# Side-by-side value products for two more heads, and a new order at the end of the feed-forward stage

**Profiler page.** One profiled execution on the slowest core, in us unless ns is written; L12 is line 12 of the kernel. 1 busy time (PEld: TensorE's weight loads), 2 busy tenths in 40 slices (PEclk: granted clock), 3 DMA queues, 4 the chain that ended last, 5 costly groups with the idle time before them and its releaser, 6 DMA issues.

```text
span 331.5 us, 5192 instructions
## 1 busy us (share of the span) xinstructions
PE 317.1 (96%) x1866; PEld 293.4 (89%) x1866; DVE 260.7 (79%) x454; ACT 172.6 (52%) x284; POOL 171.1 (52%) x177
## 2 busy tenths in 40 slices
PE   4899999999999999999999999999999999999992
PEld 3799998888999999999999999999997878888760
DVE  4999999878477777956999377989889853768686
ACT  2834553242333345554333688988999753414620
POOL 5695686767677575700088546544977450200004
PEclk9999999999999999999999999999999999999998
DMA  7879545684937658497333452233235100000005
GB/s 261 307 249 350 217 128 190 150 298 77 316 116 166 240 149 240 117 341 262 124 127 125 128 179 71 73 113 111 87 90 175 65 0 2 0 0 1 2 2 190
DMA packets 28312, 48.37 MB, mean 146 GB/s; under 512 B 13712, under 2 KB 18688, under 8 KB 28288
## 3 DMA queue, kind: packets, MB, share of 16 engines
q1 hardware_dynamic: 23984, 40.92, 38.7%
q10 hardware_dynamic: 2096, 4.72, 4.5%
q0 software_dynamic: 2208, 2.42, 2.7%
HBM read 38.58 MB, written 3.96 MB: 128 GB/s over the span
## 4 chain that ended last, share of the span: by engine, by line
PE 86%; DVE 8%; ACT 3%; issue 1%; DMA 1%; DVEq 0%; ACTq 0%
PE psum L516 23%; PE psum L517 23%; PE psum L518 23%; PE psum L646 5%; PE psum L621 2%; PE psum L620 2%; DVE pT_lo L1263 2%; PE psum L661 1%; PE psum L660 1%; PE psum L787 1%; DVE probs L1135 1%; PE psum L811 1%; ACT probs L907 1%; DVE ffn_out L1437 1%; DMA rows<-x_rows 1%
## 5 line engine op out<-in xcount | busy, mean ns | idle before, releaser
L841 ACT ACTIVATE w_hi<-raw 128x1024 fp32r<-128x1024 f32 x56 | 58.6, 1055 | 17.7 <-PE psum L518 15.8
L458 POOL DMA_INDIRECT layer<-staged x48 | 53.1, 1105 | 26.0 <-DMA layer<-staged 9.9
L422 POOL TENSOR_TENSOR w_lo<-raw,w_hi 128x1024 fp32r<-128x1024 f32 x20 | 50.4, 2528 | 29.1 <-ACT w_hi L841 27.5
L518 PE MATMUL psum<-xT_hi,w_lo 128*128 128x384 f32 x184 | 61.8, 336 | 0.0
L516 PE MATMUL psum<-xT_hi,w_hi 128*128 128x384 f32 x184 | 61.8, 336 | 0.0
L517 PE MATMUL psum<-xT_lo,w_hi 128*128 128x384 f32 x184 | 61.8, 336 | 0.0
L1041 DVE TENSOR_TENSOR w_lo<-raw,w_hi 128x1024 fp32r<-128x1024 f32 x36 | 45.9, 1278 | 7.1 <-ACT w_hi L841 6.8
L484 POOL TENSOR_SCALAR probs<-probs,row_inv 128x384 f32<-128x384 f32 x48 | 27.3, 585 | 33.4 <-DVE row_inv L1142 33.4
L894 ACT ACTIVATE yT_hi<-psum,bias 128x384 fp32r<-128x384 f32 x24 | 14.0, 581 | 57.0 <-PE psum L518 54.8
L516 PE MATMUL psum<-yT_hi,w_hi 128*128 128x384 f32 x128 | 43.1, 337 | 0.0
L518 PE MATMUL psum<-yT_hi,w_lo 128*128 128x384 f32 x128 | 43.0, 336 | 0.0
(11 more groups left out here) (186 smaller groups left out, 675.9 us busy)
## 6 DMA issues: line engine op xcount, KB each, us to landing
raw<-weights SPq DMA_DIRECT2D x56, 512.0 KB, 4.3
ffn_raw<-w_gate_up ACTq DMA_DIRECT2D x6, 512.0 KB, 4.9
layer<-picked SPq DMA_DIRECT2D x3, 576.0 KB, 8.1
rows<-x_rows SPq DMA_DIRECT2D x3, 512.0 KB, 4.0
k_hi<-k_hi SPq DMA_DIRECT2D x16, 96.0 KB, 2.2
k_lo<-k_lo SPq DMA_DIRECT2D x16, 96.0 KB, 2.1
ffn_raw<-w_down ACTq DMA_DIRECT2D x4, 352.0 KB, 6.0
out_rows<-rows SPq DMA_DIRECT2D x5, 256.0 KB, 2.0
```

The costliest lines, as they stand in the source:

```text
L422: pool.tensor_tensor(w_lo[:, r, :], raw[r][:], w_hi[:, r, :].bitcast(F32), ALU.subtract) \
L458: pool.indirect_dma_start(layers[g], bass.IndirectOffsetOnAxis(ap=staged[b][:, 0, g:g + 1], axis=0), staged[b][:, 1, g:g + 1], None).then_ ...
L518: return pe.matmul(out_ap, a_lo, b_hi, start=False, stop=last)
L841: act.activation(w_hi[:, r, :], raw[r][:], ACT.Copy).then_inc(hi_split, 1)
```

**Timings so far.**

| what | value |
|---|---|
| time, median of 3 runs (lowest, highest) | 333.24 us (333.12, 333.67) |
| the profiled execution's own time, and its span | 333.24 us, 331.5 us |
| PE busy, share of the span | 317.1 us, 96% |
| VectorE busy, share of the span | 260.7 us, 79% |
| PE in the chain that ended last, share of the span | 86% |
| PE busy from 270.0 to 277.0 us | 7.00 of 7.00 us |
| PE busy from 318.8 to 320.0 us; granted clock | 0.83 of 1.20 us; 1.00 |
| granted clock of every stretch read from 255.0 to 326.0 us | 1.00 |

**Task.**

```python
def _act_fake_quant(x, clip_factor):
    scale = jax.nn.sigmoid(clip_factor) * jnp.max(jnp.abs(x)) / QMAX
    return jnp.clip(_ste_round(x / scale), -QMAX - 1.0, QMAX) * scale
...
scores = jnp.einsum('hnd,hmd->hnm', q2, k2) * scale + mask[None]
attn = jax.nn.softmax(scores, axis=-1)
out = jnp.einsum('hnm,hmd->hnd', attn, v2)
out = out.transpose(1, 0, 2).reshape(N, OUT_F)
return out @ wo.T + bo
...
xq = _act_fake_quant(x, clip_x[0])
gate = jnp.einsum('bsh,ih->bsi', xq, _weight_fake_quant(w_gate))
up = jnp.einsum('bsh,ih->bsi', xq, _weight_fake_quant(w_up))
h = _act_fake_quant(jax.nn.silu(gate) * up, clip_down[0])
return jnp.einsum('bsi,hi->bsh', h, _weight_fake_quant(w_down))
...
x = x + _L0_gnn_ref(_layernorm(x, axis=-1), ...)
x = x + _L0_ffn_ref(_layernorm(x, axis=-1)[None], ...)[0]
```

**Modification.** Heads 14 and 15 join `SIDE_BY_SIDE`. VectorE takes the third gate ahead of the first up. TensorE makes the second half of `spread_scales` and one `keep_warm` matmul after `spread_top(1)`; the two and nine `keep_warm` matmuls of before are gone. `hidden` of the first 128 rows is rounded and clipped in two pieces (tile 0, then tiles 1 and 2), and down's first matmul waits for the first piece alone. ScalarE rounds the third 128 rows too, which VectorE did before.

```diff
--- before.py
+++ after.py
@@ -273,7 +273,7 @@
             return sum(2 if kind == "gate_up" else 4 for kind, _ in FFN_JOBS[:j + 1])
 
 
-        SIDE_BY_SIDE = range(11)
+        SIDE_BY_SIDE = (*range(11), HEADS - 2, HEADS - 1)
 
         def by_head(ap):
 
@@ -813,21 +813,23 @@
                 mm.then_inc(ups_done, 1)
             pe.wait_ge(diagonals_ready, KT)
             spread_scales(0)
-            spread_scales(1)
-            pe.wait_ge(gates_used, 2)
-            keep_warm(2, GATE_UP_BANKS[0][1])
             top_as_row(1)
             spread_top(1)
-            keep_warm(9, GATE_UP_BANKS[0][1])
-
+            spread_scales(1)
+            keep_warm(1, GATE_UP_BANKS[0][1])
+
+            def down(m, h, t):
+                w = min(P, I - t * P)
+                return pe.matmul(bank[2 * m + h], hqT[0:w, t, m * P:(m + 1) * P],
+                                 downT[0:w, t, h * HALF:(h + 1) * HALF], start=(t == 0), stop=(t == IT - 1))
+
+            pe.wait_ge(hq_ready, 1)
+            down(0, 0, 0)
             for m in range(NT):
+                pe.wait_ge(hq_ready, m + 2)
                 for h in range(2):
-                    for t in range(IT):
-                        if h == 0 and t == 0:
-                            pe.wait_ge(hq_ready, m + 1)
-                        w = min(P, I - t * P)
-                        mm = pe.matmul(bank[2 * m + h], hqT[0:w, t, m * P:(m + 1) * P],
-                                       downT[0:w, t, h * HALF:(h + 1) * HALF], start=(t == 0), stop=(t == IT - 1))
+                    for t in range(m == 0 and h == 0, IT):
+                        mm = down(m, h, t)
                     mm.then_inc(down_done, 1)
 
         @block.scalar
@@ -1013,8 +1015,9 @@
             take_spread(0)
 
             act.wait_ge(quant_ready, 2)
-            act.activation(hidden_i[:, :, P:2 * P], hidden[:, :, P:2 * P], ACT.Identity, scale=top[:, 7:8]) \
-                .then_inc(hidden_rounded, 1)
+            for m in range(1, NT):
+                s = slice(m * P, (m + 1) * P)
+                act.activation(hidden_i[:, :, s], hidden[:, :, s], ACT.Identity, scale=top[:, 7:8]).then_inc(hidden_rounded, 1)
             take_spread(1)
 
             act.wait_ge(out_second, NT + 1)
@@ -1406,8 +1409,8 @@
 
             gates(0)
             gates(1)
+            gates(2)
             ups(0)
-            gates(2)
             largest(0)
             ups(1)
             largest(1)
@@ -1418,13 +1421,13 @@
             dve.tensor_reduce(top[:, 1:2], top[:, 10:10 + len(UPS)], AX.X, ALU.max).then_inc(top_ready, 1)
             top_of_row(1)
             scale_from_top(1)
-            for m in range(NT):
+            for m, tiles in ((0, slice(0, 1)), (0, slice(1, IT)), (1, slice(0, IT)), (2, slice(0, IT))):
                 s = slice(m * P, (m + 1) * P)
-                if m == 1:
-                    dve.wait_ge(hidden_rounded, 1)
+                if m:
+                    dve.wait_ge(hidden_rounded, m)
                 else:
-                    step(dve.tensor_scalar(hidden_i[:, :, s], hidden[:, :, s], top[:, 7:8], None, ALU.mult))
-                clip_rounded(hqT[:, :, s], hidden_i[:, :, s]).then_inc(hq_ready, 1)
+                    step(dve.tensor_scalar(hidden_i[:, tiles, s], hidden[:, tiles, s], top[:, 7:8], None, ALU.mult))
+                clip_rounded(hqT[:, tiles, s], hidden_i[:, tiles, s]).then_inc(hq_ready, 1)
 
             def blocks_add(b, first, last):
                 s = slice(first, last)
```

**After the run.** The edit hardly moved the run time (-0.36%).

The changed kernel takes 332.15 us (median of 6 runs, 331.94 to 332.35) against 333.38 us before (6 runs, 333.12 to 333.67). The ratio is 0.9964 with a 95% interval of 0.9954 to 0.9975, so the kernel is 1.23 us faster. (The 333.24 us ahead of the prediction is the median of three of the six runs before.) The profiled execution has a span of 330.4 us, against 331.5 us.

The account below looks back on a forecast made before the run. TensorE was taken to set the end around heads 14 and 15, staying in the chain until the output projection ends. Terms -1.04 + 0.05 - 0.3 + 0.05 gave about -1.25 us, so 332.0 us, range 331.4 to 332.7.

Parts of the forecast that it names:

- all that follows moves up with TensorE: Behind head 15: VectorE has slack and the weight splits follow TensorE, so they move with it; no separate size.
- The heads' term: Heads 14 and 15: six passes instead of nine save 0.52 us per head, 1.04 us for two; at most 0.1 us waiting.
- The earlier maximum and the turning freed: FFN's end: maximum perhaps 0.2 us earlier, turning no longer waits for scales and warming passes; together 0.3 us gained.
- The split of the first 128 rows: Before down: VectorE pays fixed costs twice, second piece about 0.25 us later than the whole; loss up to 0.1 us.
- VectorE's saving on the third rows balances the split: FFN's end: leaving the third rows to ScalarE saves VectorE time that roughly balances the split's cost.
- The way to the other side: 317.8 to 321 us: TensorE mostly idle, clock 1.2 GHz, down about 4 us longer, ending near 336 us; little weight.

**Why the prediction came out as it did.**

The forecast was 332.0 us, a gain of 1.25 us on 333.24 us; the kernel took 332.15 us, a gain of 1.23 us on the 333.38 us of all six runs before. The mechanism held in the main, and two of its terms missed.

- **Main cause.** Most of the gain comes from six fewer passes on TensorE, three each at heads 14 and 15, in a stretch where it is busy without a gap. With only these two heads put side by side the kernel took 332.47 us against 333.32 us, 0.85 us of the 1.23 us, and in its trace the 0.89 us gained between head 15's turning and the first up were still there at the first scaled group of down. The step that all that follows moves up with TensorE held. The new order at the end of the FFN gives the rest: alone, it took 332.93 us against 333.32 us, 0.39 us.
- **The heads' term was set too high.** The forecast took 1.04 us for the six passes and counted at most 0.1 us of waiting against it, 0.05 us in the sum; the traces before and after show 0.90 us, so the loss was 0.14 us. The place was right: the VectorE instruction added for head 14, whose result frees the way for head 15's passes, ended at 274.74 us, 0.01 us after TensorE was due there. What was missed is what a wait costs beyond its length: TensorE started 0.05 us later, and the weight load that otherwise runs a pass ahead had waited too, so that the first pass held the second up for 0.28 us where 0.174 us is usual. With head 15 alone put side by side, no such wait arose and the full 0.52 us came through.
- **The earlier maximum and the turning freed: 0.3 us forecast, 0.33 us measured.** VectorE takes the third gate ahead of the first up, so that the maximum of |hidden| comes earlier, and TensorE makes the second half of the scale passes behind the turning of that maximum, with one warming pass in place of eleven. The turning starts 5.75 us after the first up in place of 6.08 us. With TensorE's old order put back, the maximum was ready 0.20 us earlier than before the change and nothing was gained, as the turning waited for TensorE's queue; with VectorE's old order put back, 0.14 us of the 0.36 us between the first up and the first scaled group were gained. No run parts the moved scale passes from the warming passes left out.
- **The split of the first 128 rows was given a loss of up to 0.1 us, 0.05 us in the sum; it costs nothing.** The second piece does come 0.24 us later than the whole did, as forecast, but the step left out that by then the first of the group's three matmuls has already run. With the first rows rounded whole, the first scaled group came 1.73 us after the first rounding, and split, 1.74 us. VectorE's own price is real: 0.48 us of rounding became 0.28 + 0.35 us. The Trainium skill, VectorE: DVE Perf Modes, section on the TRN2 errata, says that operations reading SBUF pay a fixed extra latency per instruction. By these durations the trace agrees: a third of the columns took 0.28 us of 0.48 us, well over a third of the time. That VectorE's saving on the third rows balances the split is not shown: no run leaves out ScalarE's part alone, and in the changed kernel VectorE is idle for 0.29 us ahead of the first scaled group, so that time saved on it there buys nothing.
- **The way to the other side did not come, and its premise failed.** With fewer warming passes TensorE was to be idle for most of 317.8 to 321 us and its clock to fall to 1.2 GHz. The changed kernel's windows show TensorE, its weight loads, VectorE, ScalarE and GpSimd busy, then the granted clock, DMA share and GB/s:

```profile
316.00:317.80 1.80, 1.08 (x11) 0.89 (x9) 1.59 (x6) 0.60 (x1) 0.00 (x0) 1.00 0.00 0
317.80:318.70 0.90, 0.53 (x3) 0.32 (x4) 0.28 (x1) 0.00 (x0) 0.00 (x0) 1.00 0.00 0
318.70:319.90 1.20, 1.20 (x11) 1.05 (x10) 0.99 (x5) 0.64 (x2) 0.00 (x0) 1.00 0.05 14
319.90:321.00 1.10, 0.98 (x5) 0.34 (x5) 0.77 (x4) 0.96 (x2) 0.00 (x0) 1.00 0.00 0
```

From 317.8 to 321 us TensorE was busy for 0.53 + 1.20 + 0.98 = 2.71 of 3.20 us, as the scale passes moved there from ahead of the turning. Its longer idle times lie in the first two windows, 0.72 of 1.80 us and 0.37 of 0.90 us, and the granted clock was 1.00 in every window read from 308 to 325 us, through the end of down. What the clock does in the idle stretch that was feared, no run shows.

The forecast gain was 0.09 us too high at the heads, 0.03 us too low at the turning and 0.05 to 0.07 us too low at the rounding (0.05 us of loss forecast; from the first rounding to the first scaled group 1.76 us before and 1.74 us after), so the misses nearly cancelled. That the sum came within 0.02 us of the measured gain is in part luck.

**What to carry to other kernels.**

Where one engine is busy without a gap, count its instructions: removing six passes of 0.174 us (1.04 us) moved everything behind by 0.90 us. Then look at the result that the next passes wait for, since a dependence chain that used to fit inside the removed time can become the new wait, and a short wait also holds up the weight load that would have run ahead of the pass. An earlier result on one engine is worth nothing while the engine that takes it is busy with other work in its queue: here the consumer's new order alone gave 0.14 us, the earlier result alone nothing, and both together 0.36 us.

**What the runs showed of the hardware.**

A wait of TensorE cost more than its length: at 274.79 us, after being due at 274.73 us, the first pass took 0.28 us to the next start, and its weight load started with it. Where head 15 alone was changed and no wait stood there, the load started at 275.08 us, the pass at 275.30 us, and the next pass 0.18 us later. A float32r pass of 384 columns took about the same time with 64 columns of weights and with 128: before the change head 14's passes of 64 columns start 0.173 us apart (270.95 to 272.33 us for eight), and head 15's of 128 columns 0.174 us. So a pass saved counts the same at either head, and the 128-column weight that holds both parts costs TensorE no more per pass. The Trainium skill, TensorE: Matmul & The Clock Gate, section Back-to-back issue gap, gives an isolated gap of N / 2.4 + 2.5 ns at full clock. By that an estimate for 384 columns is 162.5 ns; the traces show 174 ns for these float32r passes, and the measurement decides. In the changed kernel TensorE's granted clock stayed at 1.00 through 316.0 to 318.7 us with 1.08 of 1.80 and 0.53 of 0.90 us busy.
